# Merged VectorE operations, half-row scores, early constants and packed expert numbers in an attention and expert-FFN kernel

## The chip, the cores and the metric

The kernel runs on one core of one Trainium2 chip. The metric is the device time of one launch in microseconds (us). Nothing is computed on the host.

## What is computed

Sequences of 32 tokens, 128 of them, width 256: 4096 tokens. First a block of attention on a mixed input, then 16 experts of which each token takes two.

```python
def attn(x, wq, wk, wv, wp):            # 16 heads of 16, causal over 32 tokens
    # _bitlinear: normalise a token (mean, variance), round it to 127 steps of its
    # largest element, round the weights to -1, 0, 1 of their mean; then a product
    q, k, v = _bitlinear(x, wq), _bitlinear(x, wk), _bitlinear(x, wv)
    p = softmax(causal(q @ k.T / 4))
    return _bitlinear(p @ v, wp)

x = x + attn(einsum('bct,bcd->bdt', x, w1[ids0]), wq, wk, wv, wp)
h = einsum('bct,bcd->bdt', x, w2[ids1])
probs = softmax(h @ router_w);  two experts per token, their weights made to sum to 1
x = x + sum over the two experts of  weight * (silu(h @ gate_w[e]) * (h @ up_w[e])) @ down_w[e]
```

## The kernel before

The tokens stand in 32 tiles of 128 rows (four sequences each), and four tiles are a group (`TG`), so there are 8 groups. Each engine has its own list of instructions, written out by hand: a function `iteration(it)` per engine calls the steps of several groups, and semaphores alone join the engines. Iteration `it` does the normalising and the projections of group `it`, the scores and softmax of group `it - 1`, the end of the attention of group `it - 2` and the mixing, router and ranking of group `it - 3`; GpSimd (POOL) scatters the rows of group `it - 4` to a DRAM list per expert. There are 12 iterations. After them come 79 expert tiles of 128 gathered rows, and then an addition of the two expert rows of each token.

The steps that the change touches, in the order of the data:

- **Start.** `const_ok` says that GpSimd has made the identity, the ones and the masks. TensorE needs it to sum `wabs` (L1069), from which VectorE rounds the weights (L754 to L765). GpSimd also gathers the two mixing matrices (L426), which go through DRAM into the block-diagonal `bd1` that `mix1` (L1091) takes.
- **Normalising.** VectorE takes moments (L779, L785, L787, L788) from `mix1`'s result, ScalarE subtracts the mean (`centre`, L563), VectorE finds the largest element (L802 to L806) and rounds (`round_x`, L825), TensorE transposes (`transpose_x`, L1100). In iteration 0 ScalarE also copies the transposed weights between them (`copy_w`, L553). The same stands for the attention's output: L572 (`centre_o`), L832 to L840, L581 (`round_o`), L1114.
- **Keys.** VectorE scales the keys (L857), and eight DMAs a group (L343, `spread_k`) lay them into `kx`, in which a head has 16 rows of its own and the other rows of its column block are zeros. So one product with all 128 rows gives the scores of eight heads.
- **Scores.** `scores(g, t)` adds the causal mask (L1176) and eight products (L1180) into one PSUM bank of 512 columns, of which there are two, for even and odd `t`. ScalarE copies the bank (`copy_scores`, L635), VectorE takes the maximum (L867), GpSimd subtracts it (L481), ScalarE takes the exponential (L646), TensorE transposes (L1193) and attends (L1208).
- **Rows and numbers.** `choose` and `place` make each row's weight and place; `step_o` (L847, L849) the scale of the projection. `put_pad` (L502) is one scatter of padding rows that waits for `padi_ok`.
- **Experts.** A tile has two transposes (L1335), the gate and up product (L1342), a transpose (L1348) and the down product (L1353). The two products address their weights by a register. TensorE loads 28 + 2 registers before the tiles 0, 28 and 56.

## Time and profile before

| | us |
|---|---|
| median of 3 runs (lowest, highest) | 474.66 (473.85, 476.56) |
| the profiled execution: its time | 474.62 |
| its span in the trace | 472.8 |
| busy in the span: TensorE, VectorE, ScalarE, GpSimd | 329.2, 269.1, 245.3, 213.4 |
| `mix1` of groups 0, 1, 2 begins at | 15.71, 35.53, 57.45 |
| `mix1` of groups 3, 4, 5 begins at | 78.19, 102.43, 127.97 |
| `mix1` of groups 6, 7 begins at | 152.97, 178.34 |
| first expert tile begins at | 280.86 |

The span runs from the first to the last instruction; 1.8 us of the execution's time lie outside it. A row of the timeline gives a start and a duration in us, the engine (PE is TensorE, PEld its weight load, DVE VectorE, ACT ScalarE, SPq the DMA queue of SyncE), the line, what is written and read, how many instructions the row joins, and in brackets how long the engine stood idle before it and what released it.

### The profile page before, as it was taken

Reading aid. Unit: us, or ns where it says so; the run is one execution under the profiler, and the core shown is the slowest. Engines: PE = TensorE matmul, PEld = TensorE weight load, DVE = VectorE, ACT = ScalarE, POOL = GpSimd, SP = SyncE. Lnnn points to the kernel's source line nnn. Section 1 sums busy time; section 2 is a strip of 40 time slices with the busy share of each in tenths; the row PEclk is TensorE's granted clock in tenths of the full one; section 3 lists DMA queues with packets and bytes.
Section 4 is the critical chain, followed back from the end, with each engine's and each line's share of the span. In section 5 each row is a group of like instructions: output and inputs, shape, how many; then the busy total and the mean of one; then the engine's idle time right before and its main releaser. Section 6 shows DMA issues by size and latency. Waiting matters only on the chain.

```text
span 472.8 us, 10865 instructions
## 1 busy us (share of the span) xinstructions
PE 329.2 (70%) x3210; PEld 246.2 (52%) x3225; DVE 269.1 (57%) x929; ACT 245.3 (52%) x580; POOL 213.4 (45%) x232
## 2 busy tenths in 40 slices
PE   0546979999898989878755029987878778894000
PEld 0332647666565657555645018766767667672000
DVE  1635487888888898967571823333233333331575
ACT  9152768878778787858442104544344544452000
POOL 3661232234737365556486433555345455455000
PEclk9997999999999999999856558999799999998555
DMA  6506455435453617157575363444344445420899
GB/s 226 176 16 129 91 127 140 105 58 143 115 147 110 175 39 179 54 157 178 161 202 156 146 203 111 146 128 143 95 132 144 130 128 155 127 88 2 314 399 352
DMA packets 76896, 68.87 MB, mean 146 GB/s; under 512 B 41002, under 2 KB 65967, under 8 KB 76720
## 3 DMA queue, kind: packets, MB, share of 16 engines
q1 hardware_dynamic: 65200, 44.03, 35.8%
q0 software_dynamic: 7296, 20.02, 11.7%
q10 hardware_dynamic: 4352, 4.20, 2.5%
q8 instruction: 28, 0.46, 0.4%
q14 instruction: 20, 0.16, 0.1%
HBM read 35.36 MB, written 30.62 MB: 140 GB/s over the span
## 4 chain that ended last, share of the span: by engine, by line
PE 40%; DVE 22%; issue 10%; DVEq 6%; DMA 5%; SPq 5%; another core or an unknown queue 4%; ACT 3%; POOL 3%; POOLq 1%; ACTq 0%
PE bank L1342 13%; PE bank L1353 7%; PE bank L1335 3%; SPq L412 3%; DMA arena<-y_d 3%; DVE stats L885 2%; PE bank L1348 2%; PE bank L1180 2%; PE bank L1208 2%; DVE cen L878 2%; DVE X L895 2%; PE bank L1129 2%; PE bank L1114 2%; DVE stats L779 1%
## 5 line engine op out<-in xcount | busy, mean ns | idle before, releaser
L536 POOL DMA_INDIRECT y_d<-cen,di x79 | 77.5, 981 | 81.5 <-ACT cen L737 56.5
L1044 DVE SCALAR_TENSOR_TENSOR kT<-kT,hrow,bank 128x96 f32<-128x96 f32 x79 | 24.8, 314 | 104.9 <-ACT kT L732 91.7
L491 POOL DMA_INDIRECT routed<-hrow,posi x64 | 63.3, 989 | 21.3 <-issue 15.7
L1342 PE MATMUL bank<-arena,qT 128*128 x316 | 68.7, 342 | 4.4 <-ACT qT L727 4.4
L481 POOL TENSOR_TENSOR sc<-sc,mx 128x512 f32<-128x512 f32 x32 | 33.6, 1049 | 68.8 <-DVE mx L867 68.3
L1342 PEld LDWEIGHTS bank<-arena,qT 128*128 128x128 f32 x316 | 52.1, 199 | 6.4 <-issue 6.2
L1353 PE MATMUL bank<-arena,sc 96*128 x158 | 50.0, 399 | 0.8 <-issue 0.7
L737 ACT ACTIVATE cen<-bank 128x256 f32<-128x256 f32 x79 | 30.4, 385 | 37.1 <-PE bank L1353 27.6
L1335 PE MATMUL bank<-ident,hrow 128*128 128x128 f32 x158 | 31.9, 284 | 24.2 <-DMA hrow<-routed 19.0
L727 ACT ACTIVATE qT<-bank 128x256 f32<-128x256 f32 x79 | 30.3, 383 | 25.1 <-PE bank L1335 23.6
L1335 PEld LDWEIGHTS bank<-ident,hrow 128*128 128x128 f32 x158 | 22.8, 147 | 33.4 <-DMA hrow<-routed 19.5
L732 ACT ACTIVATE kT<-bank 128x96 f32<-128x96 f32 x79 | 20.0, 253 | 38.9 <-PE bank L1342 32.8
L1180 PE MATMUL bank<-arena,qT 128*32 128x256 f32 x512 | 36.4, 404 | 0.0
L1348 PE MATMUL bank<-ident,kT 128*96 128x128 f32 x79 | 22.6, 287 | 13.7 <-DVE di L1046 13.5
L657 ACT ACTIVATE pT<-bank 128x512 f32<-128x512 f32 x32 | 19.6, 612 | 20.7 <-PE bank L1193 14.2
L1353 PEld LDWEIGHTS bank<-arena,sc 96*128 96x128 f32 x158 | 24.3, 194 | 6.9 <-issue 3.8
L1208 PE MATMUL bank<-vx,pT 128*32 128x68 f32 x1024 | 23.0, 227 | 6.2 <-DVE cen L878 3.8
L1208 PEld LDWEIGHTS bank<-vx,pT 128*32 128x32 f32 x1024 | 17.5, 109 | 14.6 <-issue 8.0
L635 ACT ACTIVATE sc<-bank 128x512 f32<-128x512 f32 x32 | 19.4, 607 | 9.4 <-PE bank L1180 9.4
L867 DVE TENSOR_REDUCE mx<-sc 128x16 f32<-128x512 f32 x32 | 21.8, 680 | 4.3 <-ACT sc L635 4.3
L646 ACT ACTIVATE pr<-sc,s_qk 128x512 f32<-128x512 f32 x32 | 23.3, 728 | 0.0
L1051 DVE COPY sc<-bank 96x128 f32<-96x128 f32 x79 | 21.9, 278 | 1.6 <-remote 0.7
(169 smaller groups left out, 706.1 us busy)
## 6 DMA issues: line engine op xcount, KB each, us to landing
hrow<-routed SPq DMA_DIRECT2D x79, 129.0 KB
arena<-y_d SPq DMA_DIRECT2D x16, 512.0 KB, 12.8
v_d<-v_sb SPq DMA_DIRECT2D x8, 544.0 KB, 3.9
vx<-v_d SPq DMA_DIRECT2D x32, 136.0 KB
X<-in_x SPq DMA_DIRECT2D x8, 512.0 KB, 3.5
arena<-kT SPq DMA_DIRECT2D x64, 64.0 KB
out_x<-X ACTq DMA_DIRECT2D x16, 256.0 KB, 7.8
arena<-in_L_ffn_gate_w SPq DMA_DIRECT2D x4, 384.0 KB
```

Of the source, the lines that this page charges most:

```text
L481: g_.tensor_tensor(sc[t % 2][:, :, :], sc[t % 2][:, :, :], mx[t % 2][:, :].unsqueeze(2).to_broadcast([P, H, SEQ]), ALU.subtract).then_inc( ...
L491: g_.indirect_dma_start(routed, bass.IndirectOffsetOnAxis(ap=posi[g % 2][:, t, k:k + 1], axis=0), hrow[:, g % 2, t, k, :], None).then_inc( ...
L536: g_.indirect_dma_start(y_d, bass.IndirectOffsetOnAxis(ap=di[:, n:n + 1], axis=0), ye[n], None, bounds_check=Y_ROWS - 1, oob_is_err=False) ...
L727: a_.activation(xeT[j % 2], bank[j % 2][:, 0:D].rearrange("p (c t) -> p c t", c=KC), ACT.Copy).then_inc(xeT_copied, 1)
L737: a_.activation(ye[n], bank[6 + n % 2][:, 0:D], ACT.Copy).then_inc(ye_copied, 1)
L1044: v.scalar_tensor_tensor(out=hh[n % 2], in0=sg[n % 2], scalar=xe[n][:, D + 1:D + 2], in1=bank[2 + n % 2][:, F:2 * F], op0=ALU.mult, op1=AL ...
L1180: last = t_.matmul(ps_s[t % 2][b * SEQ:(b + 1) * SEQ, c * HC * SEQ:(c + 1) * HC * SEQ], qT[g % 2][:, c, cols], kx[g % 2][:, c, :, cols], s ...
L1208: last = t_.matmul(o[b * SEQ:(b + 1) * SEQ, :, c, :], pT[t % 2][:, c, b * SEQ:(b + 1) * SEQ], vx[:, t * BT + b, :, c * VW:(c + 1) * VW], s ...
L1335: last = t_.transpose(bank[j % 2][:, c * P:(c + 1) * P], xe[j][:, c * P:(c + 1) * P], ident[:, :])
L1342: last = t_.matmul(bank[2 + n][:, 0:2 * F], xeT[n][:, c, :], gu[:, c, bass.ds(expert[m + LAG - 1], 1), :].rearrange("p o f -> p (o f)"), s ...
L1348: t_.transpose(bank[4 + n][0:F, 0:P], hh[n], ident[:, :]).then_inc(hhT_ready, 1)
L1353: t_.matmul(bank[6 + n][:, 0:D], hhT[n], dw[:, bass.ds(expert[m], 1), :].rearrange("p o d -> p (o d)"), start=True, stop=True).then_inc(ye ...
```

## The change

- **GpSimd's start**: the constants are made first, then the first gather, then the zeroing of `bd1` and `bd2`, the small constants and the second gather. The mask `causal_b` is finished by VectorE behind `moments_x(0)`.
- **TensorE's start**: `keep_busy(n)` issues `n` products of 512 columns whose result nobody reads: 12 as soon as `const_ok` is there, 12 behind the sum of `wabs`, 16 behind `transpose_w`, 8 in iteration 1 ahead of the attention's part.
- **VectorE**: `nmean` and `veps` are gone (ScalarE computes mean minus x by a scale of -1, the sign is undone by `am_neg`; GpSimd adds EPS itself); `s_qk`, `s_v`, `s_p` are one operation each; `posf` is gone; `round_x` is gone from VectorE and stands on ScalarE behind `centre_o`; adding 2·TOPK·GT to the slots is GpSimd's (`number`).
- **Half-row scores**: `kx` has four heads a half, so a tile has 16 products of 64 rows and 128 columns in place of 8 of 128 rows and 256 columns, and two masks of 256 columns. Rows 0 to 63 write one bank, rows 64 to 127 the other (`pair`), and one copy takes both. So there is one pair for all tiles: `scores(t)` waits for the copy of `t - 1`. The zeroing of `kx` is half as large. In group 0 four of the eight DMAs are issued by ScalarE.
- **Expert numbers**: six of them, base 16, are packed in a register; 14 registers are loaded once, and each product's address is divided and masked out of them.
- **`put_pad`** stands four scatters later in the last iteration.

```diff
-    kx = [arena[:, i * KX_WORDS:(i + 1) * KX_WORDS]...]
+    kx = [arena[:, 2 * i * KX_WORDS:(2 * i + 1) * KX_WORDS].rearrange("p (c h t) -> p c h t", c=KC, h=HR) for i in range(2)]
@@ gpsimd: start
-            for i in range(2):
-                last = g_.memset(bd1[i][:, :, :, :], 0.0)
-            last.then_inc(bdz_ok, 1)
...
-            pool.wait_ge(ids_in, 32)
-            for i, table in enumerate((w_mix1, w_mix2)):
-                g_.indirect_dma_start(mix_rows[i], None, ...).then_inc(mix_got[i], 16)
             pool.drain()
...
             g_.memset(warm[:, :], 0.0).then_inc(const_ok, 1)
+            pool.wait_ge(ids_in, 32)
+            get_mix(0)
+            for i in range(2):
+                last = g_.memset(bd1[i][:, :, :, :], 0.0)
+            last.then_inc(bdz_ok, 1)
...
+            get_mix(1)
@@ gpsimd: last iteration
                 scatter(it - 4, 0, 0)
-                if it == GROUPS + STAGES - 1:
-                    put_pad()
...
                 scatter(it - 4, 1, 1)
+                if it == GROUPS + STAGES - 1:
+                    put_pad()
@@ scalar
+                    act.dma_start(kx[0][rows, :, h % HR, :], kT[rows, :, :]).then_inc(kx_in, 16)   # h = 4..7, group 0
+            def round_x(g):
+                wait(act, mul_x_ok, g, 1, 1)
+                for t in range(TG):
+                    last = a_.activation(cen[:, 0, t, :], cen[:, 0, t, :], ACT.Copy, bias=MAGIC, scale=mul[:, 0, t:t + 1])
+                last.then_inc(z1_ok, 1)
...
-                a_.activation(sc[t % 2][:, :, :].rearrange("p h j -> p (h j)"), ps_s[t % 2][:, :], ACT.Copy).then_inc(sc_copied, 1)
+                a_.activation(sc[t % 2][:, :, :].rearrange("p (c r k) j -> p r c (k j)", c=KC, r=2),
+                              pair[:, :, 0:HALF].rearrange("p r (c n) -> p r c n", c=KC), ACT.Copy).then_inc(sc_copied, 1)
@@ vector
-                v.tensor_scalar(nmean[:, i, :], mv[:, i, :, 0], -1.0, None, ALU.mult)
-                v.tensor_scalar(veps[:, i, :], mv[:, i, :, 1], EPS, None, ALU.add).then_inc(done, 1)
...
-                dve.drain()
-                v.tensor_tensor(step_of[:, 1, :], amax[:, 1, :], rstd[:, 1, :], ALU.mult)
-                dve.drain()
-                v.tensor_scalar(s_p[:, :], step_of[:, 1, :], am[:, 3:4], None, ALU.mult)
+                v.scalar_tensor_tensor(out=s_p[:, :], in0=amax[:, 1, :], scalar=am_neg[:, 3:4], in1=rstd[:, 1, :], op0=ALU.mult, op1=ALU.mult)
@@ tensor: scores
-                if t >= 2:
-                    wait(pe, sc_copied, g, TG, t - 1)
+                if t >= 1:
+                    wait(pe, sc_copied, g, TG, t)
...
+                        for r in range(2):
+                            rows = slice(r * P // 2, (r + 1) * P // 2)
+                            last = t_.matmul(ps_s[r][b * SEQ:(b + 1) * SEQ, c * HR * SEQ:(c + 1) * HR * SEQ], qT[g % 2][rows, c, cols], kx[g % 2][rows, c, :, cols],
+                                             start=False, stop=True, skip_group_check=True)
@@ tensor: experts
-                pe.load(experts, expert_of[0:1, k:k + len(experts)])
+            pe.load(words, expert_of[0:1, :])
+            def expert(k):
+                return (words[k // PACK] // E ** (k % PACK)) % E
```

How the order changes, at three places. GpSimd at the start of the program (`ident` to `own` are the constants, `qT` the target of the gathers), before and after:

```order
L423 MEMSET own 128x4
L423 MEMSET half 128x8
L426 DMA qT<-in_L_cond_weights,ids 128x1024 x2
L429 ISA
L429 AFFINE_SELECT ident<-ident 128x128
L430 AFFINE_SELECT before<-before 128x128
L432 AFFINE_SELECT seen<-seen 128x128
L433 AFFINE_SELECT own<-own 128x4
L435 AFFINE_SELECT own<-own 128x4
L436 CAST ident_b<-ident 128x128
L438 MEMSET warm 128x1
```

```order
L427 MEMSET own 128x4
L427 MEMSET half 128x8
L429 ISA
L429 AFFINE_SELECT ident<-ident 128x128
L430 AFFINE_SELECT before<-before 128x128
L432 AFFINE_SELECT seen<-seen 128x128
L433 AFFINE_SELECT own<-own 128x4
L435 AFFINE_SELECT own<-own 128x4
L436 CAST ident_b<-ident 128x128
L438 MEMSET warm 128x1
L443 DMA qT<-in_L_cond_weights,ids 128x1024
L448 MEMSET bd_0 128x512
```

The one gather in the second list stands behind `warm`, which signals `const_ok`; the other is 17 rows further down.

ScalarE in iteration 3, from `copy_h` of group 0 to `copy_x` (`hrow` is `copy_h`, `sc` is `copy_scores`), before and after:

```order
L666 ACTIVATE hrow<-bank 128x2x256 x2
L635 ACTIVATE sc<-bank 128x512
L572 ACTIVATE cen<-cen,nmean 128x256 x4
L635 ACTIVATE sc<-bank 128x512
L666 ACTIVATE hrow<-bank 128x2x256 x2
L590 ACTIVATE xq<-bank 128x512 x2
L646 ACTIVATE pr<-sc,s_qk 128x4x4x32
```

```order
L711 ACTIVATE hrow<-bank 128x2x256 x2
L679 ACTIVATE sc<-pair 128x2x2x128 x2
L600 ACTIVATE cen<-cen,mv 128x256 x4
L668 ACTIVATE cen<-cen,mul 128x256 x4
L711 ACTIVATE hrow<-bank 128x2x256 x2
L618 ACTIVATE xq<-bank 128x512 x2
L691 ACTIVATE pr<-sc,s_qk 128x4x4x32
```

Both score copies now stand ahead of `centre_o` (L572, now L600), and `round_x` (L668) stands between it and the second `copy_h`.

TensorE in iteration 3, from the first scores to `project_v` (L1100, now L1147, is `transpose_x`; L1257, now L1307, the router), before and after:

```order
L1176 MATMUL bank<-causal_b,ident_b 128x512
L1180 MATMUL bank<-arena,qT 32x256 x8
L1257 MATMUL bank<-rw,hT 128x16 x8
L1176 MATMUL bank<-causal_b,ident_b 128x512
L1180 MATMUL bank<-arena,qT 32x256 x8
L1232 MATMUL bank<-ident,hT 128x128 x4
L1176 MATMUL bank<-causal_b,ident_b 128x512
L1180 MATMUL bank<-arena,qT 32x256 x8
L1100 MATMUL bank<-ident,cen 128x128 x8
L1124 MATMUL bank<-ident,step_of 128x128 x4
L1161 MATMUL bank<-wT,xq 128x256 x4
L1129 MATMUL bank<-xq,wT 128x512 x2
```

```order
L1224 MATMUL pair<-causal_b,ident_b 128x256 x2
L1230 MATMUL pair<-arena,qT 32x128 x16
L1307 MATMUL bank<-rw,hT 128x16 x8
L1224 MATMUL pair<-causal_b,ident_b 128x256 x2
L1230 MATMUL pair<-arena,qT 32x128 x16
L1282 MATMUL bank<-ident,hT 128x128 x4
L1147 MATMUL bank<-ident,cen 128x128 x8
L1224 MATMUL pair<-causal_b,ident_b 128x256 x2
L1230 MATMUL pair<-arena,qT 32x128 x16
L1171 MATMUL bank<-ident,s 128x128 x4
L1208 MATMUL bank<-wT,xq 128x256 x4
L1176 MATMUL bank<-xq,wT 128x512 x2
```

The third scores stood ahead of `transpose_x` and stand behind it now; each scores step has 16 products in place of 8.

## Rows read from the trace of the kernel before

**Rows 1.** The page, part 4: the chain that ended last, shares by engine.
```profile
PE 40%; DVE 22%; issue 10%; DVEq 6%; DMA 5%; SPq 5%; another core or an unknown queue 4%; ACT 3%; POOL 3%; POOLq 1%; ACTq 0%
```

**Rows 2.** Busy time by stretch (group 0's scores, one iteration, behind the first reload).
```profile
core 0: us, PE busy (x) PEld busy (x) DVE busy (x) ACT busy (x) POOL busy (x), PEclk, DMA share, GB/s
...
42.00:48.00 6.00, 5.89 (x43) 1.82 (x47) 3.27 (x12) 1.20 (x2) 1.05 (x1) 0.50 0.60 137
...
152.97:178.34 25.37, 23.27 (x312) 16.15 (x312) 22.11 (x78) 19.93 (x43) 14.15 (x15) 1.00 0.43 110
...
331.61:338.44 6.83, 5.38 (x18) 4.68 (x19) 0.89 (x5) 1.65 (x5) 1.96 (x2) 0.50 0.25 79
```

**Rows 3.** Timeline, 0 to 36 us: POOL, VectorE (start us, us, engine, line).
```profile
3.85 1.13 POOL L426 DMA_INDIRECT qT<-in_L_cond_weights,ids  x1 [1.27 <-DMA ids<-in_itok_B]
...
7.37 2.29 DVE L752 TENSOR_REDUCE wabs<-X 128x4 f32<-128x2048 f32 x1 [7.37 <-DMA X<-in_L_attn_wp]
...
12.48 0.29 POOL L429 TENSOR_SCALAR_AFFINE_SELECT ident<-ident 128x128 f32<-128x128 f32 x1 [6.23 <-issue]
...
14.13 0.10 POOL L438 MEMSET warm<- 128x1 f32 x1
...
14.97 0.16 DVE L754 TENSOR_SCALAR am<-bank 128x4 f32<-128x4 f32 x1 [5.31 <-PE bank L1069]
...
21.07 1.42 DVE L779 BATCH_NORM_STATS2 stats<-bank 128x6 f32<-128x256 f32 x4
```

**Rows 4.** Timeline, 0 to 48 us: from copy_w to the first scores.
```profile
24.73 1.96 ACT L553 ACTIVATE wT<-bank 128x1024 bf16<-128x1024 bf16 x2
...
28.39 1.97 PE L1100 MATMUL bank<-ident,cen 128*128 128x128 f32 x8 [6.20 <-DVE cen L825]
...
36.01 3.78 SPq L343 DMA_DIRECT2D arena<-kT  x6
...
42.11 0.61 PE L1176 MATMUL bank<-causal_b,ident_b 128*128 128x512 bf16 x1 [4.62 <-DMA arena<-kT]
...
42.65 1.94 PE L1180 MATMUL bank<-arena,qT 128*32 128x256 f32 x16
```

**Rows 5.** Timeline of iteration 6, TensorE.
```profile
152.97 0.59 PE L1091 MATMUL bank<-X,bd 128*128 128x256 f32 x2
...
160.47 1.07 PE L1180 MATMUL bank<-arena,qT 128*32 128x256 f32 x16
...
163.58 1.07 PE L1180 MATMUL bank<-arena,qT 128*32 128x256 f32 x16
...
166.39 1.09 PE L1100 MATMUL bank<-ident,cen 128*128 128x128 f32 x8
...
178.34 1.31 PE L1091 MATMUL bank<-X,bd 128*128 128x256 f32 x4
```

**Rows 6.** Timeline of the same iteration, ScalarE and VectorE.
```profile
164.28 1.14 DVE L825 TENSOR_SCALAR cen<-cen,mul 128x256 f32<-128x256 f32 x4
...
164.72 0.60 ACT L635 ACTIVATE sc<-bank 128x512 f32<-128x512 f32 x1 [0.44 <-PE bank L1180]
...
171.63 1.71 ACT L581 ACTIVATE cen<-cen,mul 128x256 f32<-128x256 f32 x4 [0.57 <-DVE mul L840]
```

**Rows 7.** Timeline, 243 to 245 us: VectorE and POOL.
```profile
243.88 4.10 DVE L849 TENSOR_SCALAR s_p<-step_of,am 128x4 f32<-128x4 f32 x1
...
244.40 3.55 POOL L497 MEMSET arena<- 128x4128 f32 x1
```

**Rows 8.** Timeline, 266 to 281 us: the last scatters and the first expert tile.
```profile
266.68 0.95 POOL L502 DMA_INDIRECT routed<-arena,pad_i  x1 [2.19 <-DVE pad_i L1016]
...
280.86 1.45 PE L1335 MATMUL bank<-ident,hrow 128*128 128x128 f32 x4 [18.97 <-DMA hrow<-routed]
```

**Rows 9.** Timeline of the expert tiles: TensorE behind the two reloads.
```profile
333.06 0.66 PE L1335 MATMUL bank<-ident,hrow 128*128 128x128 f32 x2 [2.70 <-issue]
...
387.48 0.41 PE L1335 MATMUL bank<-ident,hrow 128*128 128x128 f32 x2 [2.50 <-issue]
```

More of the change, by code:

```diff
@@ L30 @@
 HC = P // HD
+HR = HC // 2
+HALF = KC * HR * SEQ
 VW = HD + 1
@@ L694, in iteration @@
                 copy_scores(it - 1, 0)
+                copy_scores(it - 1, 1)
                 centre_o(it - 2)
-                copy_scores(it - 1, 1)
+                round_x(it)
                 copy_h(it - 3, 1)
@@ L946, in place, with see @@
                 dve.drain()
-                v.tensor_reduce(posf[:, :, :], posh[:, :, :, :], AX.X, ALU.add)
+                with nc.allow_low_precision(reason="one whole number below 2**24 and zeros"):
+                    v.tensor_reduce(posi[g % 2][:, :, :], posh[:, :, :, :], AX.X, ALU.add).then_inc(pos_ok, 1)
+            def see():
+                dve.wait_ge(const_ok, 1)
+                v.tensor_tensor(seen[:, :, :], seen[:, :, :], own[:, :].unsqueeze(2).to_broadcast([P, BT, SEQ]), ALU.mult)
                 dve.drain()
-                v.tensor_copy(posi[g % 2][:, :, :], posf[:, :, :]).then_inc(pos_ok, 1)
+                v.tensor_reduce(causal[:, :], seen[:, :, :].rearrange("p b j -> p j b"), AX.X, ALU.add)
+                dve.drain()
+                v.tensor_scalar(causal_b[:, :], causal[:, :], 1.0, -NEG, ALU.subtract, ALU.mult).then_inc(causal_ok, 1)
             def iteration(it):
@@ L964, in iteration @@
                 step_x(it)
-                round_x(it)
                 row_max(it - 1, 0)
@@ L1065, in _, with keep_busy @@
             t_ = nc.tensor
+            def keep_busy(n):
+                for _ in range(n):
+                    t_.matmul(ps_pt[:, :], ones_b[:, :], ones_b[:, :].unsqueeze(1).to_broadcast([P, TG, P]), start=True, stop=True)
+            pe.wait_ge(const_ok, 1)
+            keep_busy(12)
             pe.wait_ge(wabs_ok, 1)
-            pe.wait_ge(const_ok, 1)
             t_.matmul(bank[0][:, 0:4], ones[:, :], wabs[:, :], start=True, stop=True).then_inc(am_sum, 1)
+            keep_busy(12)
             def transpose_w():
@@ L1281, in iteration @@
                     transpose_w()
+                    keep_busy(16)
+                if it == 1:
+                    keep_busy(8)
                 attend(it - 2, 2)
@@ L1341, in step @@
                     for c in range(KC):
-                        last = t_.matmul(bank[2 + n][:, 0:2 * F], xeT[n][:, c, :], gu[:, c, bass.ds(expert[m + LAG - 1], 1), :].rearrange("p o f -> p (o f)"), start=(c == 0), stop=(c == KC - 1))
+                        last = t_.matmul(bank[2 + n][:, 0:2 * F], xeT[n][:, c, :], gu[:, c, bass.ds(expert(k - 1), 1), :].rearrange("p o f -> p (o f)"), start=(c == 0), stop=(c == KC - 1))
                     last.then_inc(gu_ready, 1)
@@ L1352, in step @@
                     since(pe, ye_copied, k, 5)
-                    t_.matmul(bank[6 + n][:, 0:D], hhT[n], dw[:, bass.ds(expert[m], 1), :].rearrange("p o d -> p (o d)"), start=True, stop=True).then_inc(ye_ready, 1)
+                    t_.matmul(bank[6 + n][:, 0:D], hhT[n], dw[:, bass.ds(expert(k - LAG), 1), :].rearrange("p o d -> p (o d)"), start=True, stop=True).then_inc(ye_ready, 1)
             for k in range(EXPERT_TILES + LAG):
-                if k % LOADED == 0:
-                    experts = experts_of(k)
-                step(k, experts)
+                step(k)
 _INS = ["x", "itok_B_0_7", "itok_B_1_198", "L0_cond_weights", "L0_attn_wq", "L0_attn_wk", "L0_attn_wv", "L0_attn_wp",
```

134 lines of the change are left out of this document (76 added, 58 removed).

## The prediction

> **What bounds the kernel now.** I read the chain that ended last first, then the busy time by stretch, then the timelines of the places that the change touches. The chain belongs to TensorE for 40% and to VectorE for 22%; the next share is "issue", 10% [rows 1]. So no single engine is the bound, and each stage has to be read for itself. There are four.
>
> *Start.* `const_ok` comes with the row of `warm` at 14.13. GpSimd began its gathers at 3.85 and then stood idle for 6.23 before the first mask [rows 3]: a drain waits there for both gathers. The sum of `wabs` needs the constants, and VectorE had its own part at 7.37 + 2.29 = 9.66. What follows is one chain: VectorE rounds the weights from 14.97 and comes to the moments of group 0 at 21.07 [rows 3], ScalarE copies the weights at 24.73, `transpose_x` begins at 28.39 after 6.20 idle, and TensorE waits 4.62 for the keys' DMAs until 42.11 [rows 4]. Group 0's scores run at half the clock [rows 2]: 1.94 a step, where a later step has 1.07 [rows 4, 5].
>
> *Middle.* From `mix1` of group 2 at 57.45 on, an iteration takes 20.7, 24.2, 25.5, 25.0 and 25.4 us (differences of the starts in the table). In iteration 6 TensorE is busy for 23.27 of 25.37 at the full clock, VectorE for 22.11, ScalarE for 19.93 [rows 2]. TensorE runs from `mix1` at 152.97 to the end of the second scores, 163.58 + 1.07 = 164.65, nearly without a gap; `round_x` on VectorE ends at 164.28 + 1.14 = 165.42, and the third scores, standing before `transpose_x` at 166.39, cover it [rows 5, 6]. TensorE's order is the bound, with VectorE close behind.
>
> *Tail.* Ranking and scatters: TensorE stands idle for 18.97 until the first expert tile at 280.86 [rows 8]; GpSimd and VectorE decide here.
>
> *Experts.* TensorE at mostly full clock, with two stops of 2.70 and 2.50 for registers [rows 9]; behind the first it falls to half the clock for 6.83 us [rows 2].
>
> **The start, -8.0 (bounds -5 and -10).** Made first, the constants are there at about 3.7: the masks took 14.13 + 0.10 - 12.48 = 1.75 [rows 3], added to a start that no gather precedes. The later end of the sum is then VectorE's 9.66, and 14.97 moves to about 9.7 to 10. VectorE's chain to the moments is 6.1 long (14.97 to 21.07) and loses `causal_b` from it: 16.0 to 16.2, which is 5 earlier. `mix1` of group 0 begins at 15.71, set by `bd1`; one gather less before it leaves it there or brings it forward. `round_x` now stands behind the weights' copies on ScalarE and takes 1.7 there, as `round_o` does [rows 6], in place of 1.14: transposes at about 23.7, -4.7. `keep_busy` holds the full clock over the products behind them, which ran at half: another -1.4. Then the keys' eight DMAs: six of them took 3.78 to issue on one queue [rows 4], 0.63 each; four and four on two queues save at most 2.5, but ScalarE's four stand behind its copies of `v`, so I take 0.6. First scores at 35.4, -6.7. Three scores steps lose 0.87 each by the clock, 2.6; I take 1.3 of it, since group 1's `round_x`, now late on ScalarE, is the next thing waited for. That makes -8.0: `mix1` of group 2 at 49.4. `keep_busy` is 48 products of 512 columns. The one mask product of that width took 0.38 to 0.61 with its fixed part; should the 16 behind `transpose_w` themselves run at half clock and outlast the wait they fill, they cost 3: that is the weaker bound.
>
> **The middle, +4.8 (bounds -5 and +10).** Three things move on TensorE. (1) A scores step has 16 products on half the rows, half as wide; the step takes 1.00 start to start now (160.47 to 161.47, where the next row begins, [rows 5]: 160.47 + 1.07 less the overlap). If the two halves run side by side I take 0.65, -0.35 a step, four steps an iteration (bounds 0 and -0.5). (2) With one pair of banks in place of two single ones the second scores wait for the first copy, which the router's products cover. (3) ScalarE has to copy the second scores before `centre_o` and `round_x`: end of scores at 152.97 + 10.98 (11.68 - 2 x 0.35), copy 0.5 to 0.6 (`sc`, [rows 6]), `centre_o` 1.6 and `round_x` 1.7 at `round_o`'s price, 0.1 each between. The rounded x is there 14.9 after `mix1`; on VectorE it was there 12.45 after it. The third scores are no longer in front of the transposes, so TensorE waits: transposes begin 15.0 after `mix1`, where they began 166.39 - 152.97 = 13.42 after it. Loss 1.6. From the transposes to the next `mix1` it was 178.34 - 166.39 = 11.95, with about 1.35 of waits (for the keys, the quantised x and others); ScalarE and VectorE have had 1.6 longer for them, so they go. The third and fourth scores save 0.35 of what remains and the third's whole step (0.95 now) is added: 11.1. Period 15.0 + 11.1 = 26.1, less 0.1 for `step_o`: 26.0 in place of 25.35. That is +0.65 for each of iterations 4 to 7, 2.6; the two shorter ones before rise more (+1.0 and +1.6), since they had less in front of their transposes; iteration 8, without a normalising, gains 0.4. Together +4.8. VectorE loses 1.14 of `round_x` and some six small operations of 0.2 per iteration, and becomes slack: worth nothing if (3) holds. If VectorE's chain of the moments was what held TensorE, this is where a gain comes from: the bound of -5 is 0.7 an iteration, the waits of 1.35 less half.
>
> **The tail, -4.4 (-2 to -6).** `put_pad` waited 2.19 for its list, with the other scatters behind it [rows 8]; four scatters later the list is there: -2.2. VectorE's `s_p` took 4.10, where it takes a quarter of a us in the iterations, and ended when the clearing on GpSimd, 244.40 + 3.55 = 247.95, ended [rows 7]. Merged into one operation it comes some tenths earlier, before or into the clearing: I take -1.1 (0 to -4). Merged moments, `posf` and `step_o` on this chain: -1.1. By the Trainium skill's "GPSIMD Engine Reference", Specifications, GpSimd shares its memory interfaces with VectorE instructions of two SBUF inputs: the merged operation has two, so coming during the clearing it would be held as before, and the term would be 0 in place of -1.1.
>
> **The experts, -4.5 (-2 to -7).** The two reloads are gone. The first cost 2.70 and the slow clock behind it: of the 6.83 at half clock TensorE was busy 5.38 [rows 2], half of which is lost, 2.7. Of these 5.4 I take off 1.5, since other tiles wait for their rows anyway: 3.9. The second cost 2.50 less what its neighbours had in hand, 1.2. [...]
>
> **Sum.** -8.0 + 4.8 - 4.4 - 4.5 = -12.1. The profiled execution took 474.62, the median is 474.66, so one serves for the other: 462.5. In the span, 472.8 - 12.1 = 460.7.
>
> **The rivals.**
> *The forecast*, 457 to 467: chance 0.42.
> *The middle loses nothing.* VectorE at 22.11 of 25.37 was the partner that held TensorE; its merges then pay for ScalarE's wait, and the period stays at 25.3 or falls a little. For it: `round_x` ended only 1 before the transposes. Against it: TensorE's row has no wait there. 462.5 - 4.8 - some 3 to 4 of gain = 454; chance 0.22.
> *ScalarE becomes the bound.* 19.93 + 1.7 = 21.6 busy an iteration, but in a fixed order with each step waiting for TensorE: `copy_q`, `copy_v` and the attention's steps slip by 2 more an iteration over four: 470; chance 0.18.
> *Slower: the halves do not run side by side.* TensorE would empty itself between the two row halves and whole-array products. There are 32 scores steps of 16 such products. Without overlap, a step costs what it did or 0.3 more: 32 x 0.35 = 11 beyond my forecast, less what waits absorb: 472. From 0.08 us a step more it passes 474.6; with 0.5 a step, 488. For it: the trace of before has no product on 64 rows, though its attention products use 32 (too small to tell). Against it: column quarters do overlap in [rows 5], since 16 passes of 256 columns end in 1.07, and there too the shape changes at each side (128*128 to 128*32) without a gap in the rows. Chance 0.10. The Trainium skill's "TensorEngine Tiling (Array Packing)" says under Key Properties that changing the tiling mode drains TensorE. That is what this rival would be made of at each side of a step; no row here has its price.
> *The start gives little*: `mix1` of group 0 is bound by its DMAs, or the filler products stand in the way. It gives -3 in place of -8: 467; chance 0.08.
>
> **How the numbers follow.** The value is that of the likeliest case. The cases centred below the low end 452 or above 470.5 are the rest of the slower rival (0.10) and the outer edges of the second, about 0.1: that leaves 8 in 10. 0.5% is 2.4 us, about what can be told from no change. Faster by over 0.5% (below 472.3) hold the first three, the last, and a quarter of the slower rival: 0.87 with a little taken off for the unforeseen. Within 0.5%: 0.06. Slower (over 477): 0.07.
>
> **What would show it.** `warm` at about 3.7; `transpose_x` of group 0 at 23.7; first scores at 35.4 and at the full clock; `mix1` of group 2 at 49.4; a period of 26.0 with 3 us of TensorE idle, released by ScalarE's `round_x`, before `transpose_x`; `mix1` of group 7 at 175; the padding scatter without a wait; the first expert tile at 273; no stop over 2 us in the experts. The prediction is wrong if the period stays at 25.3 or below, if a scores step of 16 products takes over 1.0, if TensorE's clock falls during the start in spite of the filler, or if another wait takes the register load's place.

## The result and the profile after

The changed kernel is slower: 486.62 us in the median of 10 runs (482.4 to 488.97), where the kernel before has 473.55 in 10 runs beside it (469.55 to 476.56). The ratio is 1.0268, 95% interval 1.0219 to 1.0317. The forecast was 462.5, with a range of 452 to 470.5. The profiled execution took 485.94, its span is 484.2.

The span after is 23.5 above the 460.7 that the prediction worked out for it. The same marks as in the prediction divide this (starts in us):

| | before | predicted | after | after above prediction |
|---|---|---|---|---|
| `mix1` of group 2 | 57.45 | 49.4 | 58.61 | 9.2 |
| from there to `mix1` of group 7 | 120.9 | 125.6 | 136.3 | 10.7 |
| from there to the first expert tile | 102.5 | 98.3 | 100.3 | 2.0 |
| from there to the end of the span | 191.9 | 187.4 | 189.1 | 1.7 |

The middle holds the loss against the kernel before, the start the gain that did not come. The third stretch also holds one iteration of the middle, that of group 7. First the chain that ended last (part 4 of the page), where [rows 1] had 40% for TensorE, and the busy time of the iteration that begins at 138.89, with two stretches inside it (columns as in [rows 2]):

```profile
PE 50%; issue 13%; ACT 11%; DMA 8%; DVE 6%; SPq 5%; POOL 3%; DVEq 1%; another core or an unknown queue 1%; ACTq 1%; POOLq 0%
```

```profile
core 0: us, PE busy (x) PEld busy (x) DVE busy (x) ACT busy (x) POOL busy (x), PEclk, DMA share, GB/s
...
138.89:167.01 28.12, 23.59 (x380) 18.20 (x381) 20.35 (x66) 21.21 (x46) 14.78 (x18) 0.88 0.49 121
...
149.75:153.10 3.35, 0.00 (x1) 0.01 (x1) 3.11 (x15) 3.35 (x10) 2.51 (x5) 0.67 0.24 41
...
150.91:157.73 6.82, 4.63 (x48) 3.66 (x49) 4.28 (x11) 4.90 (x11) 5.40 (x6) 0.50 0.42 126
```

One iteration is 28.12 long, where [rows 2] had 25.37, although TensorE has hardly more busy time (23.59) and VectorE less (20.35). For 3.35 us TensorE does nothing, and in a stretch of 6.82 that begins within this gap the granted clock is 0.50. That is 1.2 GHz in place of 2.4. In the kernel before no iteration from that of group 2 to that of group 7 had such a stretch. The timeline of the stretch, TensorE:

```profile
138.89 1.03 PE L1138 MATMUL bank<-X,bd 128*128 128x256 f32 x4
...
146.38 1.96 PE L1307 MATMUL bank<-rw,hT 128*128 128x16 f32 x16
...
148.49 0.67 PE L1230 MATMUL pair<-arena,qT 64*32 64x128 f32 x32
...
153.10 1.97 PE L1147 MATMUL bank<-ident,cen 128*128 128x128 f32 x8 [3.35 <-ACT cen L668]
...
155.42 1.10 PE L1230 MATMUL pair<-arena,qT 64*32 64x128 f32 x32
...
167.01 1.03 PE L1138 MATMUL bank<-X,bd 128*128 128x256 f32 x4
```

Read it from the top. A scores step takes 0.60 from 148.49 to the next row at 149.09, where [rows 5] had 1.00: the halves do run side by side. Then the transposes of x begin 14.21 after `mix1` (13.42 before), released by ScalarE. They take 1.97 in place of 1.09, the third scores (155.42) 1.10 in place of 0.67. ScalarE in the same stretch shows why the rounded x is late:

```profile
147.11 0.63 ACT L679 ACTIVATE sc<-pair 128x512 f32<-128x512 f32 x1
...
149.27 0.60 ACT L679 ACTIVATE sc<-pair 128x512 f32<-128x512 f32 x1 [1.52 <-PE pair L1230]
...
149.76 1.69 ACT L600 ACTIVATE cen<-cen,mv 128x256 f32<-128x256 f32 x4
...
151.35 1.69 ACT L668 ACTIVATE cen<-cen,mul 128x256 f32<-128x256 f32 x4
```

ScalarE has the first scores copied at 147.74 and waits 1.52 for the second scores. Only then come `centre_o` (L600) and `round_x` (L668), which ends at 153.04. VectorE had the factor for it (`mul`) at 148.53. The start, timeline of GpSimd, TensorE and VectorE in turn:

```profile
3.56 0.10 POOL L438 MEMSET warm<- 128x1 f32 x1
...
3.71 4.65 PE L1110 MATMUL bank<-ones_b 128*128 128x512 bf16 x12 [3.71 <-POOL warm L438]
...
11.30 0.59 PE L1115 MATMUL bank<-wabs,ones 128*128 128x4 f32 x2 [2.94 <-DVE wabs L800]
...
17.67 3.68 PE L1138 MATMUL bank<-X,bd 128*128 128x256 f32 x8 [1.89 <-DMA bd<-mix_d]
...
27.75 1.74 PE L1147 MATMUL bank<-ident,cen 128*128 128x128 f32 x8 [2.05 <-ACT cen L668]
...
41.80 0.61 PE L1224 MATMUL pair<-causal_b,ident_b 128*128 128x256 bf16 x2 [3.07 <-DMA arena<-kT]
...
8.96 2.29 DVE L800 TENSOR_REDUCE wabs<-X 128x4 f32<-128x2048 f32 x1 [8.96 <-DMA X<-in_L_attn_wp]
...
15.81 1.23 DVE L815 TENSOR_SCALAR X<-X 128x2048 bf16<-128x2048 f32 x1
...
21.39 0.76 DVE L822 BATCH_NORM_STATS2 stats<-bank 128x6 f32<-128x256 f32 x2 [0.94 <-PE bank L1138]
```

The constants came at 3.6 (14.1 in [rows 3]) and the rounded weights 3.2 earlier, at 17.04. It is not more because VectorE's own sum of `wabs` began 1.6 later than in [rows 3], at 8.96: the last weight had landed later. And `mix1` of group 0 waited for `bd1` until 17.67 (15.71 before) and then took 3.68, where e7 below has 1.99 at the full clock. So the last moments began at 21.39, where the first ones of [rows 3] began at 21.07 with all the data there. The transposes and the first scores came 0.6 and 0.3 earlier than in [rows 4]. The tail, timeline of VectorE, GpSimd and TensorE in turn:

```profile
260.52 0.21 DVE L878 SCALAR_TENSOR_TENSOR s_p<-amax,am_neg,rstd 128x4 f32<-128x4 f32 x1
...
264.21 3.55 POOL L524 MEMSET arena<- 128x4128 f32 x1
...
283.56 0.97 POOL L529 DMA_INDIRECT routed<-arena,pad_i  x1 [0.30 <-issue]
...
295.12 1.24 PE L1388 MATMUL bank<-ident,hrow 128*128 128x128 f32 x4 [21.35 <-DMA hrow<-routed]
```

`s_p` (L878) takes 0.21 where [rows 7] had 4.10; the clearing (L524) now comes after it. The padding scatter (L529) has 0.30 ahead of it, where [rows 8] had 2.19. But from the clearing on GpSimd's scatters follow each other, most of them 1.27 apart, with no wait of more than 0.3, and the first tile waits for them. No stop over 1.7 is left among the expert tiles ([rows 9] had 2.70 and 2.50).

### The profile page after: what moved, and what is told of

It is laid out like the page before. It is cut to its first block, busy times and chain, and to the rows that moved or that the text cites. A ratio compares the mean times of both kernels' runs of the same rounds, so it can differ in the third digit from the quotient of the medians.

```text
span 484.2 us, 11986 instructions
## 1 busy us (share of the span) xinstructions
PE 339.0 (70%) x3802; PEld 260.5 (54%) x3817; DVE 251.1 (52%) x844; ACT 254.2 (53%) x612; POOL 215.6 (45%) x262
## 4 chain that ended last, share of the span: by engine, by line
PE 50%; issue 13%; ACT 11%; DMA 8%; DVE 6%; SPq 5%; POOL 3%; DVEq 1%; another core or an unknown queue 1%; ACTq 1%; POOLq 0%
PE bank L1406 6%; PE pair L1395 5%; PE bank L1395 5%; PE pair L1230 4%; SPq L419 3%; PE bank L1147 3%; DMA arena<-y_d 3%; PE bank L1307 3%; PE bank L1388 3%; ACT cen L668 3%; PE bank L1258 3%; POOL routed L518 2%; PE bank L1138 2%; PE bank L1243 2%; ACT cen L600 2%
## 5 line engine op out<-in xcount | busy, mean ns | idle before, releaser
L1084 DVE SCALAR_TENSOR_TENSOR kT<-kT,hrow,bank 128x96 f32<-128x96 f32 x40 | 12.6, 315 | 58.7 <-ACT kT L780 38.6
L1395 PE MATMUL bank<-arena,qT 128*128 x160 | 34.9, 343 | 2.0 <-ACT qT L775 1.9
L1395 PE MATMUL pair<-arena,qT 128*128 x156 | 32.7, 333 | 1.9 <-ACT qT L775 1.9
L1084 DVE SCALAR_TENSOR_TENSOR kT<-kT,hrow,pair 128x96 f32<-128x96 f32 x39 | 12.3, 314 | 40.3 <-ACT kT L780 22.4
L1147 PE MATMUL bank<-ident,cen 128*128 128x128 f32 x64 | 15.2, 415 | 25.1 <-ACT cen L668 25.1
L886 DVE TENSOR_TENSOR kT<-bank,s_row 128x512 f32<-128x512 f32 x16 | 11.0, 688 | 36.7 <-PE bank L1176 26.1
L679 ACT ACTIVATE sc<-pair 128x512 f32<-128x512 f32 x32 | 19.5, 610 | 17.6 <-PE pair L1230 17.6
L1395 PEld LDWEIGHTS bank<-arena,qT 128*128 128x128 f32 x160 | 26.7, 200 | 3.0 <-issue 2.8
L1147 PEld LDWEIGHTS bank<-ident,cen 128*128 128x128 f32 x64 | 12.0, 214 | 27.7 <-ACT cen L668 27.7
L1395 PEld LDWEIGHTS pair<-arena,qT 128*128 128x128 f32 x156 | 24.9, 194 | 2.6 <-issue 2.6
```

The source lines that it names most:

```text
L1084: v.scalar_tensor_tensor(out=hh[n % 2], in0=sg[n % 2], scalar=xe[n][:, D + 1:D + 2], in1=bank[2 + n % 2][:, F:2 * F], op0=ALU.mult, op1=AL ...
L1147: last = t_.transpose((ps_q, ps_k)[c][:, t * P:(t + 1) * P], cen[:, 0, t, c * P:(c + 1) * P], ident[:, :])
L1395: last = t_.matmul(bank[2 + n][:, 0:2 * F], xeT[n][:, c, :], gu[:, c, bass.ds(expert(k - 1), 1), :].rearrange("p o f -> p (o f)"), start=( ...
```

## The experiments

A ratio is always to the kernel before on the same chip, with its 95% interval. "Period" is the time between the `mix1` of one group and the next.

**e1_fill.** The first question is whether the gap itself or something in the changed work brings the clock down. The idle time is filled, nothing else:

```diff
+                if 2 <= it < GROUPS:
+                    keep_busy(14)
                 transpose_x(it, 0)
```

> The changed kernel, with 14 products of 512 columns whose result nobody reads added on TensorE ahead of the transposes of x in iterations 2 to 7, where it stands idle for 3.35 us. Theory A: the idle 3.35 us is what brings the clock down, and the half clock over the transposes, the third scores and the step's transposes costs about 2 us an iteration; with the fill the idle time is under 1 us, the granted clock stays at 1.00, the transposes take 1.1 in place of 1.97, the period falls from 27.9 to about 26, the time to about 476. Rival B: the clock falls for what the engine does (64-row products, transposes), not for what it leaves undone: the clock still goes to 0.50 once an iteration, and the time stays at 486 or rises.

Measured: 471.86, ratio 1.0044 (1.0005 to 1.0083). The periods of groups 4 to 6 are 25.4, 27.0 and 25.6, where the changed kernel had 27.9, 28.1 and 27.9.

Busy time of the filled stretch (columns as in [rows 2]):

```profile
141.36:148.07 6.71, 6.38 (x68) 3.80 (x66) 5.08 (x17) 6.00 (x14) 5.61 (x8) 1.00 0.48 127
```

And the timeline of the same kernel, TensorE:

```profile
141.36 3.18 PE L1110 MATMUL bank<-ones_b 128*128 128x512 bf16 x14
...
144.88 1.09 PE L1147 MATMUL bank<-ident,cen 128*128 128x128 f32 x8 [0.34 <-issue]
...
158.19 1.03 PE L1138 MATMUL bank<-X,bd 128*128 128x256 f32 x4
```

The fill covers 3.18, the clock stays at 1.00 and the transposes take 1.09. Products that nobody reads win back 2.2% of the time, with every order, wait and result as it was. Theory A holds for this fall of the clock. Rival B falls in its strong form: the same products, transposes and 64-row scores run at the full clock here, with 0.34 idle ahead of them. That the clock can also fall without a gap shows in e12.

**e2_round_on_vector.** `round_x` back on VectorE behind `step_x`, four operations and a drain as in the kernel before; all else as changed.

```diff
@@ scalar: iteration
-                round_x(it)
@@ vector: iteration
                 step_x(it)
+                round_x(it)
```

> The changed kernel with the rounding of x back on VectorE, behind step_x as before the change; all else as changed. Theory A: the rounded x is there about 12 us after mix1 begins, TensorE has no gap ahead of the transposes, the clock stays full, the period falls to 24 to 25 and the time to about 466 to 470. Rival C (the third scores behind the transposes, or the wait for the copy of the pair, is what lengthens the iteration): the period stays above 26.5 and the time above 478.

Measured: 458.88, ratio 0.9763 (0.9705 to 0.9821). TensorE waits 0.2 to 0.5 ahead of the transposes, the clock is 1.00 in these iterations, the periods of groups 4 to 6 are 24.8, 24.1 and 25.2. With that one step undone the change is 2.4% faster than the kernel before, in place of 2.7% slower. Rival C falls: the third scores behind the transposes cost nothing here.

**e3_round_first.** The rounding stays on ScalarE, only ahead of two others:

```diff
                 copy_scores(it - 1, 0)
+                round_x(it)
                 copy_scores(it - 1, 1)
                 centre_o(it - 2)
-                round_x(it)
```

> The changed kernel with the rounding of x still on ScalarE but ahead of the second copy of scores and of centre_o, not behind them. Theory A: the rounded x is there at about 11.5 us after mix1 in place of 14.1, TensorE's gap is about 0.6 us in place of 3.35, the clock stays full, the period is 24 to 25.5 and the time 465 to 472. Rival D (ScalarE is the bound by its 21.7 us of work an iteration, wherever the rounding stands): the period stays at 27 or more, since copy and centring come later instead.

Measured: 459.37, ratio 0.9781 (0.9726 to 0.9836). Busy time of one iteration:

```profile
125.31:149.42 24.11, 21.74 (x383) 16.69 (x381) 19.12 (x68) 20.81 (x46) 14.82 (x18) 1.00 0.56 142
```

And the timeline of the same kernel, TensorE:

```profile
135.99 1.09 PE L1147 MATMUL bank<-ident,cen 128*128 128x128 f32 x8 [0.34 <-ACT cen L668]
...
139.12 0.62 PE L1171 MATMUL bank<-ident,s 128*128 128x128 f32 x4 [1.22 <-ACT hrow L711]
```

The period is 24.11, ScalarE is busy for 20.81 of it and is not the bound: rival D falls. It was not the engine that the rounding moved to, but its place in that engine's list. The next wait shows in the last row: 1.22 for a copy of h, which stands behind `centre_o`.

**e4_no_filler.** The changed kernel without `keep_busy(12)`, `(12)`, `(16)` and `(8)`.

> The changed kernel without the 48 products of 512 columns at the start that nobody reads. If they are worth what they are for, the transposes of group 0 and what follows run at half clock and mix1 of group 2 begins 2 to 3 us later (61 in place of 58.6), the time rises by as much. If the filler itself holds the start up (the 16 behind the transposed weights), mix1 of group 2 begins at or before 58.6 and the time is equal or lower by up to 2.

Measured: 483.53, ratio 1.0288 (1.0204 to 1.0372), against 1.0268 with the filler; `mix1` of group 2 begins at 59.59, not 61. That is one us later in the trace, less than the 2 to 3 that were expected, and the intervals of the two ratios are too wide for one us: what this filler is worth stays open.

**e5_no_packing.** e3 with the 30 registers of the kernel before, loaded three times.

```diff
-            words = [pe.alloc_register(f"experts{m}") for m in range(WORDS)]
-            pe.load(words, expert_of[0:1, :])
+                experts = expert_regs[:EXPERT_TILES + LAG - k]
+                pe.load(experts, expert_of[0:1, k:k + len(experts)])
...
+                if k % 28 == 0:
+                    experts = experts_of(k)
```

> The kernel of e3_round_first with the expert numbers as before: 30 registers loaded ahead of tiles 0, 28 and 56, none packed. It prices the packing against e3 (its expert stage, from the first tile to the end, is 186.0 us). The prediction's 4.5 for the packing: two stops of 2.5 to 2.7 come back, the first with half clock behind it, and the time is 463 to 465 where e3 has 459.4. If the stops were covered by other waits: within 1.5 of e3. If the divisions cost what the loads did: not slower than e3.

Measured: 464.5, ratio 0.9808 (0.9734 to 0.9882). e3's ratio was 0.9781 on another chip, so the times don't tell them apart. The traces do: from the first tile to the end e5 takes 190.4 and e3 186.0, and e5 has a stop of 2.80 for the registers again (its timeline, TensorE):

```profile
324.69 0.66 PE L1384 MATMUL bank<-ident,hrow 128*128 128x128 f32 x2 [2.80 <-issue]
```

**e6_third_scores_first.** The changed kernel with one step moved on TensorE:

```diff
+                scores(it - 1, 2)
                 transpose_x(it, 0)
                 transpose_x(it, 1)
-                scores(it - 1, 2)
```

> The changed kernel, with the third scores of an iteration back ahead of the transposes of x on TensorE; ScalarE's order as changed. The rounded x still comes late, but a scores step of 1.0 us stands in the middle of the wait, so that TensorE is idle for about 2.2 us at one stretch in place of 3.35. If a gap of this size still brings the clock down: period 27.5 to 28, time within 3 of the changed kernel's 484. If not: the transposes take 1.1, the period is 25.5 to 26 and the time about 472, near the fill's.

Measured: 474.82, ratio 1.0027 (0.9991 to 1.0063). Busy time of the iteration of group 4; then, in that of group 5, of the gap and of the stretch at half the clock:

```profile
107.34:132.34 25.00, 21.91 (x381) 16.65 (x381) 20.52 (x67) 21.36 (x48) 14.38 (x17) 1.00 0.55 130
...
143.84:146.03 2.19, 0.00 (x1) 0.01 (x1) 2.02 (x7) 2.19 (x7) 1.05 (x2) 1.00 0.25 40
...
147.45:150.86 3.41, 3.06 (x21) 2.13 (x21) 0.90 (x3) 2.98 (x8) 2.91 (x4) 0.50 0.52 185
```

And the timeline of the same kernel, TensorE:

```profile
121.08 1.09 PE L1147 MATMUL bank<-ident,cen 128*128 128x128 f32 x8 [2.19 <-ACT cen L668]
...
146.03 1.09 PE L1147 MATMUL bank<-ident,cen 128*128 128x128 f32 x8 [2.19 <-ACT cen L668]
```

A result between the two alternatives. Each iteration from group 2 on has the gap of 2.19, and the clock does not always follow. In that of group 4 it stays full; in that of group 5 it is down for 3.41, from 1.4 behind the gap's end (the transposes still take 1.09); in that of group 6 also for 3.41, but from inside the gap, and the transposes take 1.97. The changed kernel had 6.82 in each of these three. The periods are 25.0, 25.5 and 25.6, the time near the fill's.

**e7_more_filler.** e3 with 26, 24 and 22 products in the first three fills.

> The kernel of e3_round_first with 26, 24 and 22 products that nobody reads at the start in place of 12, 12 and 16. The start's theory: what holds group 0 is mix1, which waits for bd1 until 17.7 and then runs at half the clock (3.7 us), because the filler leaves gaps of 3 and 1.9 us. With these filled mix1 takes 2.0, the second moments come 1.7 earlier, and so does all behind: mix1 of group 2 at about 54, time 457 to 458 against 459.4. Rival: the chain from bd1 on is bound elsewhere (copies of the weights, DMAs), or the longer filler stands in the way: within 0.5 of e3, or slower.

Measured: 459.89, ratio 0.9679 (0.9598 to 0.976). Busy time of the start:

```profile
7.74:38.46 30.72, 25.03 (x132) 13.32 (x131) 15.87 (x41) 12.69 (x24) 10.83 (x27) 1.00 0.52 150
...
38.46:45.29 6.83, 5.98 (x94) 3.85 (x102) 2.33 (x8) 4.13 (x9) 2.09 (x2) 0.50 0.62 100
```

And the timeline of the same kernel, TensorE:

```profile
17.93 1.99 PE L1138 MATMUL bank<-X,bd 128*128 128x256 f32 x8 [1.15 <-DMA bd<-mix_d]
...
26.33 1.09 PE L1147 MATMUL bank<-ident,cen 128*128 128x128 f32 x8 [0.76 <-ACT cen L668]
```

The clock is full from 7.74 to 38.46, `mix1` of group 0 takes 1.99 in place of 3.68, and `mix1` of group 2 begins at 52.51, where e3 had 55.81. But the traces of e5 and e11, which have e3's start, have 54.88 and 53.92, so the gain is between 1.4 and 3.3. From 38.46 on, over group 0's scores, the clock is down for 6.83. The trace agrees with the start's theory in `mix1` of group 0; the interval is too wide to say how much of the gain the time shows.

**e8_scores_copy_last.** The changed kernel with the second copy of scores behind the two other steps:

```diff
                 copy_scores(it - 1, 0)
-                copy_scores(it - 1, 1)
                 centre_o(it - 2)
                 round_x(it)
+                copy_scores(it - 1, 1)
```

> The changed kernel with ScalarE's second copy of scores behind centre_o and the rounding of x instead of ahead of them. By rows of the changed kernel centre_o can begin 1.5 us earlier, at 147.8, and the rounded x is there at about 151.1 instead of 153.05: TensorE's gap is 1.3 us, not 3.35, the clock stays full, the period 24.2 to 25.5, the time 458 to 468. If it comes out below e3 (459.4), the wait for copy_h that e3 shows behind the third scores was worth something; if the period stays over 27, the order of this one copy is not the cause.

Measured: 463.47, ratio 0.9799 (0.9741 to 0.9857). TensorE waits 1.32 ahead of the transposes, and the clock stays full (busy time of the stretch behind the gap):

```profile
134.62:141.00 6.38, 5.00 (x99) 3.69 (x100) 5.28 (x19) 6.38 (x17) 4.67 (x7) 1.00 0.50 135
```

And the timeline of the same kernel, TensorE:

```profile
135.94 1.09 PE L1147 MATMUL bank<-ident,cen 128*128 128x128 f32 x8 [1.32 <-ACT cen L668]
```

The period is 24.1, as in e3. So it is enough to move one copy of 0.6 us, with the wait of 1.52 that it brings, from ahead of two other steps to behind them: there the change gains 2%, where it lost 2.7%. The late rounding is the cause of the slowdown, and e2, e3 and e8 undo it in three ways.

**e9_best.** e8 with e7's filler, and 20 and 5 products ahead of the first scores of groups 0 and 1.

> All that has paid so far in one kernel: the changed kernel with ScalarE's second copy of scores behind centre_o and the rounding of x (as in e8), the longer filler at the start (as in e7), 20 such products in iteration 1 in place of 8, and 5 in iteration 2, both ahead of the first scores, where e7 still falls to half clock at 38.5 and 58.9. If these two falls cost what half clock costs elsewhere: mix1 of group 2 at about 51.5, of group 3 at about 72, time 2 to 4 below e11. If ScalarE sets the pace there: within 1 of e11.

Measured: 455.58, ratio 0.9679 (0.9652 to 0.9706), 4.9 below e11 beside it, more than the 2 to 4 that were expected. `mix1` of group 2 begins at 50.55, and of group 3 at 73.32. This is the lowest time of the study; it beats the kernel before by 3.2% and the changed one by 5.7% (0.9679 over 1.0268).

**e10_old_start.** e7 with GpSimd's start as in the kernel before, and 12 products behind `transpose_w`; of the first three fills only this is left.

> The kernel of e7_more_filler with GpSimd's start as in the kernel before (zeroing, both gathers, then the masks; const_ok at about 14.2), and filler only behind transpose_w (12). It prices the early constants with their filler. If they are worth what the prediction said: mix1 of group 2 at 57 or later, time 5 or more above e7 (52.5 and a ratio of 0.968). If what holds group 0 is bd1 alone: mix1 of group 2 at 53.5 to 55, 1 to 2.5 above e7.

Measured: 459.99, ratio 0.979 (0.9752 to 0.9828), the same as e11 beside it. Busy time from the transposes of group 0 on:

```profile
26.82:58.70 31.88, 24.19 (x396) 15.46 (x396) 16.69 (x48) 20.49 (x43) 10.24 (x9) 1.00 0.49 108
```

And the timeline of its start, TensorE:

```profile
13.90 0.58 PE L1114 MATMUL bank<-wabs,ones 128*128 128x4 f32 x2 [13.90 <-POOL warm L449]
...
15.33 3.78 PE L1136 MATMUL bank<-X,bd 128*128 128x256 f32 x8 [0.84 <-DMA bd<-mix_d]
...
26.82 1.10 PE L1145 MATMUL bank<-ident,cen 128*128 128x128 f32 x8 [0.84 <-ACT cen L668]
```

The constants come at 13.9, and still the transposes of group 0 begin at 26.82, and `mix1` of group 2 at 51.17: not later than in e7, where they were there ten us earlier. This comparison is not clean: e10 has the full clock over group 0's scores, e7 has half of it for 6.83, and e7's ratio is 1.1% lower, on another chip, with intervals that just overlap. Two others are better. e11, on the same chip with the early constants and their filler, has the same time. And e9, with the early constants and the full clock over these scores as here, has `mix1` of group 2 at 50.55, only 0.6 before e10. So no run shows the early constants worth more than some tenths of a us before group 2; that they are worth nothing is not shown.

**e11_round_first_2.** The measure for e9, e10 and e12, which ran beside it.

> The kernel of e3_round_first once more, as the measure for the runs beside it: a ratio of 0.975 to 0.981 to the kernel before.

Measured: 460.52, ratio 0.9797 (0.9756 to 0.9837).

**e12_half_rows_alone.** The kernel before with nothing but the half-row scores: `kx`, the masks, the 16 products and the pair with its copy as in the diff of the change.

> The kernel before with the half-row scores alone: kx with four heads a half, 16 products of 64 rows a tile, the pair of banks with one copy; all orders as before. A scores step takes 0.60 start to start in place of 1.00, 1.6 us less of TensorE's work an iteration. But with one pair the third scores now wait for the second copy, which stands behind centre_o on ScalarE. If TensorE's work is the bound: period 24 to 24.5, time 464 to 467 where the kernel before has 470 to 473.5. If the wait for the copy takes it back: within 2 of the kernel before. If it opens a gap of 2 us or more ahead of the third scores: the clock falls there and the time is above the kernel before's.

Measured: 473.67, ratio 1.0061 (1.0033 to 1.0089). Busy time of the iterations of groups 5 and 6, and of a stretch inside the latter:

```profile
130.73:155.30 24.57, 21.79 (x382) 16.47 (x381) 21.79 (x77) 19.68 (x42) 13.06 (x13) 1.00 0.50 129
155.30:181.51 26.21, 23.83 (x381) 17.50 (x380) 22.32 (x78) 20.09 (x43) 15.01 (x16) 0.93 0.45 115
...
165.82:169.23 3.41, 3.41 (x65) 2.02 (x49) 3.14 (x14) 2.44 (x6) 0.82 (x1) 0.50 0.62 111
```

And the timeline of the same kernel, TensorE:

```profile
141.63 0.39 PE L1183 MATMUL pair<-causal_b,ident_b 128*128 128x256 bf16 x2 [0.47 <-ACT sc L640]
...
146.79 0.39 PE L1183 MATMUL pair<-causal_b,ident_b 128*128 128x256 bf16 x2 [0.74 <-ACT sc L640]
...
149.39 0.59 PE L1135 MATMUL bank<-xq,wT 128*128 128x512 bf16 x2 [1.07 <-DVE kT L863]
...
163.16 1.96 PE L1266 MATMUL bank<-rw,hT 128*128 128x16 f32 x16
...
165.48 0.88 PE L1189 MATMUL pair<-arena,qT 64*32 64x128 f32 x32
```

None of the three cases that were expected is this one: the time is 0.3 to 0.9% above the kernel before's, without a gap of 2 us. The periods of groups 4 to 6 are 25.8, 24.6 and 26.2, where the kernel before has 25.5, 25.0 and 25.4. In the middle one, at the full clock, TensorE's work falls to 21.79 (23.27 in [rows 2]) and the period by 0.4 to 1.0; the waits behind the one pair (0.47 and 0.74) and for the scaled keys (1.07) hold the rest. In the other two the clock is at 0.50 for 3.41, and no wait stands close ahead of it: in the iteration of group 6 the last one over 0.1 us is 0.20, at 161.14, 4.7 us before the clock falls. TensorE was not idle but ran the router's products of 16 columns (163.16) and scores on 64 rows. The kernel before has the same router's products and no such fall; what brings the clock down here is not shown. VectorE is busy for 21.79 too, and its timeline has only two idle places in the iteration of group 5, 1.1 together.

## Why the prediction was wrong

**The step that failed: part (3) of the middle, the wait priced without the clock.** The order of events was right. The prediction had `round_x` behind the second copy and `centre_o` and TensorE waiting about 3 for it; it waited 3.35. Everything behind the transposes was then priced from rows at the full clock, 11.1 to the next `mix1`; it took 13.91. The prediction had the price of this in its own rows: in [rows 2] and [rows 9] the clock is at 0.50 for 6.83 around the end of a stop of 2.70, and the experts' term counted it. (Behind the other stop there, of 2.50, it stays at 1.00, so that a fall was a risk to be priced and not a certainty.) It was left out of the term that made a stop of 3. e1 shows it: with the gap filled and every order as it was, the mean of the three periods falls from 28.0 to 26.0 and the time by 2.2%. Every iteration from group 2 on had the gap, of 3.35 or, in the first, 3.94.

That 26.0 is also the number that was forecast is in part luck. The forecast had 15.0 to the transposes and 11.1 behind them; e1 has 13.7 to them in the three iterations and 12.3 behind them in the mean (13.3 in the one shown). The first part was over-estimated by 1.3, since the second scores ended 10.3 after `mix1` and not 11.0, and the second under-estimated by 1.2, since the waits that were to vanish did so only in part. (The terms of the second part, 11.95 - 1.35 - 0.35 + 0.95, also add to 11.2.) The changed kernel has 14.1 behind the transposes in the mean of the three: of the 3.0 above 11.1, 1.8 is the clock's, and 1.2 a size that was wrong at the full clock.

By the Trainium skill's "TensorE: Matmul & The Clock Gate", section "HAM oscillation — how this bites in real kernels", idle gaps between bursts of products drop the clock in the middle of a kernel; the trace of the changed kernel agrees, with 6.82 at 0.50 around the gap of 3.35; e12's fall without a gap is another case. The prediction did not weigh it against its own wait of 3.

**The start, -8.0, was +1.2.** The chain from the constants to the rounded weights moved as said, though by 3.2 and not 5: 1.6 of the rest is the last weight that landed later, which the prediction held at its place (9.66). The failed step is the sentence that the moments follow it. They follow `mix1` as well, and that was put at its start, 15.71, without its own duration; in the kernel before this is 3.78, where e7 has 1.99 at the full clock, and ends at 19.5. At most 1.6 could be had there (21.07 less 19.5). Then `bd1` came 2 later, with the first gather issued at 4.41 in place of 3.85 (0.6 of the 2; the rest arose in the transfers, and no run says why), and nothing was left. Both kernels of the study with GpSimd's old start have `mix1` of group 0 at 15.3 and 16.4, the eleven others at 16.8 to 18.2. Beside e11, e10 loses nothing by the old order, and in e7 a filler long enough to hold the clock brings 1.4 to 3.3 in the trace. The rival of the small gain, 467, named this place, with a chance of 0.08.

**TensorE as the bound of the middle.** Not TensorE alone, as far as e12 tells: with 1.5 less of work for TensorE the iteration at the full clock is shorter by 0.4 to 1.0 only, and the two with a fall of the clock are longer. [rows 2] had VectorE at 22.11 of 25.37, and in the iteration at 127.97 of the kernel before VectorE's idle places make 1.3 and TensorE's 2.4. So VectorE is close behind, as the prediction said; that it is the partner that holds TensorE is argued from this and not shown. The prediction priced the merged VectorE operations at nothing. e2, with the merges and VectorE at 20.05 to 21.64, has periods of 24.8, 24.1 and 25.2 at the full clock, no clear difference from e12's one full-clock iteration of 24.6. The merges alone weren't run, so what they are worth stays open.

**Right.** The saving of a scores step: 0.40 measured, 0.35 forecast. The rival of 0.10, halves that don't run side by side, falls by the same row. By the Trainium skill's "TensorEngine Tiling (Array Packing)", Key Properties, a change of mode drains TensorE; no row here shows a gap at the change from 128 rows to 64, so what it costs lies within the 0.60. The tail: the stretch from `mix1` of group 7 to the first tile is 2.3 shorter than before, for -4.4 forecast, but it holds group 7's gap and half clock. In e1, where the gap is filled, it takes 98.0, and the forecast was 98.3. `put_pad`'s 2.19 and the 3.9 of `s_p` went, together 6.1; the queue of scatters on GpSimd would account for what did not arrive, which is argued and not shown. The kernels of the study that have this tail spread from 97.3 to 102.4 there, so the fit of 0.3 says little. The experts: -2.8 for -4.5; over the kernels of the study the stage takes 184.9 to 189.8 with packed numbers (eleven) and 189.3 to 191.9 without (three), 3.3 apart in the mean. The forecast of -4.5 is 0.6 less than its two gains, 3.9 and 1.2; no run shows this 0.6, the price of the divisions, by itself, and what the runs show in its place is the stage as a whole. Whether GpSimd's clearing would hold the merged `s_p` was not tried, since it comes too late for that.

**The chances.** The slower side had 0.07, for halves that do not run side by side, which the rows rule out here. The one that decided it could be worked out from rows: a wait of 3 that is forecast, and a row with the clock behind such a wait.

## What to carry to other kernels

A forecast gap on TensorE has a second price: what stands behind it may run at half the clock. Add it from a row of the same kernel, with a chance, and treat the length of the gap, not only the sum of waits, as a quantity of the plan. When a step moves to another engine, its place in that engine's list can matter more than the engine, as e2 and e3 show: put it ahead of whatever still waits for someone. And when two engines are both above 85% busy (TensorE 92% and VectorE 87% in [rows 2]), do not price the work saved on one of them as time: of e12's 1.5 at most 1.0 came.

## What the runs showed of the hardware

The clock and the gap ahead of it, in kernels that differ in little else, in the iterations of groups 4 to 6: 3.35 idle, then 0.50 for 6.82, in all three; 2.19 idle, 1.00 throughout in one and 0.50 for 3.41 in two; 1.3 to 1.6 (e8) and 0.2 to 0.3 (e3) idle, 1.00 throughout. The fall can come from 1.4 us behind the gap's end (e6) or inside the gap (150.91 in a gap from 149.75 to 153.10). The length of the gap does not decide alone: of the two reloads in the kernel before, the stop of 2.70 had 0.50 for 6.83 and that of 2.50 none, and in e12 the clock is at 0.50 for 3.41 while TensorE is busy for all of it. Sixteen products of 64 rows and 128 columns, two and two on the halves of the rows, take 0.60 from start to start, and eight of 128 rows and 256 columns 1.00.
